# Second attention of a two-layer transformer kernel: row sums from extra columns of V, V once per batch, division in token order, row maxima two units ahead

## What was changed

- V is projected once per batch instead of once per unit. `v1_spread` lays it out by unit, each group's 32 columns holding the 8 columns of V of the head, and, at columns 16 or 17, a column of ones that GpSimd writes once ahead of the stage. Two buffers of V alternate by batch.
- The row sums come out of the product with V in rows of their own; the products `den1` and `den1_tail` are gone. Units 0 and 1 of a batch accumulate in bank 6, units 2 and 3 in bank 7.
- Each half of a batch's result is copied to SBUF, turned to token order (four transposes), divided there (`scale_result`, a reciprocal of 128x32 and one product), turned back when both halves are there (four transposes), copied, and multiplied with Wo. These four pieces (`extra`) are spread over the following units and use bank 5.
- The maxima run two units ahead and the projections three; VectorE's order of a unit is changed, and the additions of the maxima to q come first in it.
- The hardware loops over the batches are written out on TensorE, VectorE, ScalarE and GpSimd, and the moments of the next layer norm are taken for two batches ahead of the end.
- Weights of V are loaded without the zero columns, in eight transfers with runs of 32 bytes, and the experts' weight buffers lie elsewhere.

```diff
+def extra_of(u):
+
+    b, i = divmod(u, GH)
+    if i == 2 and 0 <= b < B:
+        return "turn", b, 0
+    if b > 0 and i in (0, 1, 3):
+        return ("turn", b - 1, 1) if i == 0 else ("back", b - 1, 0) if i == 1 else ("wo", b - 1, 0)
+    return None
+
...
         probt = carve(2, S)
-        vm = carve(GH, D)
-        vt = carve(GH, D)
+        vm = carve(2, GH, D)
+        vt = carve(2, GH, D)
...
-        o_raw = carve(S)
+        o_raw = carve(2, S)
+        o_tok = carve(QT, D)
         oT = carve(S)
...
+            for dst, src in ((wq1, a["Wq_slots"]), (wk1, a["Wk_slots"]), (own_group, a["tail_consts"])):
                 sp.dma_start(dst, src).then_inc(s["second_loaded"], 16)
+            for h in range(GH):
+                sp.dma_start(wv1.rearrange("p (g h d) -> p h g d", g=G1, h=GH)[:, h, :, :],
+                             a["Wv_heads"][:, h, :].rearrange("p (g h d) -> p h g d", g=G1, h=GH)[:, h, :, :]
+                             ).then_inc(s["second_loaded"], 16)
+                sp.dma_start(bv1.rearrange("p (g h d) -> p h g d", g=G1, h=GH)[:, h, :, :],
+                             a["bv_heads"].partition_broadcast(P).rearrange("p (h g e d) -> p h e g d", h=GH, g=G1, e=GH)[:, h, h, :, :]
+                             ).then_inc(s["second_loaded"], 16)
...
+            def extra_taken(kind, b, half):
+                if kind == "turn":
+                    pe.wait_ge(s["o_scaled"], 2 * b + half + 1)
+                elif kind == "back":
+                    pe.wait_ge(s["oT_copied"], b + 1)
+                else:
+                    pe.wait_ge(s["x3_done"], b + 1)
+
+            def kv1_proj(y):
+                b, h = divmod(y, GH)
+                if y > 0:
+                    pe.wait_ge(s["k1_split"], 2 * y)
+                if h == 1:
+                    pe.wait_ge(s["v1_dve"], 2 * b + 2)
+                if extra_of(y - 4) is not None:
+                    extra_taken(*extra_of(y - 4))
+                mm(ps[:, KB, 0:C], wk1[:, h, :], ctxT[:, b, :], start=True, stop=False)
+                last = mm(ps[:, KB, 0:C], neg_place[:], neg_row[:, b, :], start=False, stop=True)
+                if h == 0:
+                    pe.wait_ge(s["ctx1_ready"], b + 1)
+                    mm(ps[:, KB, 160:160 + D], cT[:, 0:P], wv1, start=True, stop=True)
+                    last = mm(ps[0:TAILS, KB, 160 + D:160 + 2 * D], cT[:, P:P + TAILS], wv1, start=True, stop=True)
+                last.then_inc(s["kv1_proj"], 1)
+
...
+            def pv1(u):
+                b, h = divmod(u, GH)
+                if h % 2 == 0 and b > 0:
+                    pe.wait_ge(s["o1_copied"], 2 * (b - 1) + h // 2 + 1)
+                pe.wait_ge(s["v1_dve"], 2 * b + 2)
+                pe.wait_ge(s["s1_taken"], (G1 + 1) * u + G1)
                 for g in range(G1):
-                    mm(ps[32 * g:32 * g + 32, 6, :], vm[:, h, 32 * g:32 * g + 32], probm[:, h % 2, g, :],
-                       start=(h == 0), stop=False)
-
-            def den1(h):
-                for g in range(G1):
-                    mm(ps[32 * g:32 * g + 32, 7, :], dim_in_group[:, h, :], probm[:, h % 2, g, :],
-                       start=(h == 0), stop=False)
-
-            def pv1_tail(u, h):
-                pe.wait_ge(s["v1_pool"], u + 1)
-                pe.wait_ge(s["s1_taken"], 2 + 5 * u + G1 + 1)
-                mm(ps[:, 6, :], vt[0:TAILS, h, :], probt[0:TAILS, h % 2, :], start=False, stop=(h == GH - 1))
-
-            def den1_tail(h):
-                mm(ps[:, 7, :], tails[0:TAILS, 1 + h, :], probt[0:TAILS, h % 2, :],
-                   start=False, stop=(h == GH - 1)).then_inc(s["pv1"], 1)
-
...
+                    mm(ps[32 * g:32 * g + 32, OB + h // 2, :], vm[:, b % 2, h, 32 * g:32 * g + 32],
+                       probm[:, u % 2, g, :], start=(h % 2 == 0), stop=False)
+
+            def pv1_tail(u):
+                b, h = divmod(u, GH)
+                pe.wait_ge(s["v1_pool"], b + 1)
+                pe.wait_ge(s["s1_taken"], (G1 + 1) * (u + 1))
+                mm(ps[:, OB + h // 2, :], vt[0:TAILS, b % 2, h, :], probt[0:TAILS, u % 2, :],
+                   start=False, stop=(h % 2 == 1)).then_inc(s["pv1"], 1)
+
+            def extra(kind, b, half, bank):
+                if kind == "turn":
+                    pe.wait_ge(s["o1_copied"], 2 * b + half + 1)
+                    for t in range(QT):
+                        last = tr(ps[:, bank, t * P:(t + 1) * P], o_raw[:, half, t * P:(t + 1) * P], ident)
+                    last.then_inc(s["turned"], 1)
+                elif kind == "back":
+                    pe.wait_ge(s["o_scaled"], 2 * b + 2)
+                    for t in range(QT):
+                        last = tr(ps[:, bank, t * P:(t + 1) * P], o_tok[:, t, :], ident)
+                    last.then_inc(s["backed"], 1)
+                else:
+                    pe.wait_ge(s["oT_copied"], b + 1)
+                    for t in range(QT):
+                        last = mm(ps[:, bank, t * P:(t + 1) * P], oT[:, t * P:(t + 1) * P], wo1[:], start=True, stop=True)
+                    last.then_inc(s["wo1"], 1)
+
+            def unit1(u):
+
+                z, y = u + 2, u + 3
+                now, ahead, next_one = 0 <= u < UNITS1, 0 <= z < UNITS1, 0 <= y < UNITS1
+                if now:
+                    scores1(u, 0)
+                    scores1(u, 1)
+                if ahead:
+                    max1(z, 0)
+                if next_one:
+                    q1_proj(y)
+                if now:
+                    scores1(u, 2)
+                if ahead:
+                    max1(z, 1)
+                if now:
+                    scores1(u, 3)
+                if next_one:
+                    kv1_proj(y)
+                if ahead:
+                    max1(z, 2)
+                if now:
+                    scores1(u, 4)
+                    pv1(u)
+                if ahead:
+                    max1(z, 3)
+                if now and extra_of(u) is not None:
+                    if next_one:
+                        pe.wait_ge(s["k1_split"], 2 * y + 2)
+                        pe.wait_ge(s["v1_dve"], 2 * (y // GH) + 2)
+                    elif extra_of(u - 1) is not None:
+                        extra_taken(*extra_of(u - 1))
+                    extra(*extra_of(u), KB)
+                if now:
+                    pv1_tail(u)
+                if ahead:
+                    rows1(z)
+
+            pe.wait_ge(s["second_loaded"], 16 * LOADS1)
...
             pe.wait_ge(s["xnT_done"], B + 1)
-            q1_proj(0, 0, 0)
...
-            q1_proj(1, 1, 0)
...
-            with pe.Fori(0, B - 1) as b:
-                unit1(b, 2, 2)
-                unit1(b, 3, 2)
-                unit1(b + 1, 0, 2)
-                unit1(b + 1, 1, 2)
-            unit1(B - 1, 2, 1)
-            unit1(B - 1, 3, 0)
-
-
+            for u in range(UNITS1):
...
+            def copy_result(b, half):
+                act.wait_ge(s["pv1"], GH * b + 2 * half + 2)
+                if b > 0:
+                    act.wait_ge(s["turned"], 2 * b + half - 1)
+                cp(o_raw[:, half, :], ps[:, OB + half, :]).then_inc(s["o1_copied"], 1)
+
+            def copy_oT(b, bank):
+                act.wait_ge(s["backed"], b + 1)
+                if b > 0:
+                    act.wait_ge(s["wo1"], b)
+                cp(oT, ps[:, bank, :]).then_inc(s["oT_copied"], 1)
+
+            def unit1(u):
+                y = u + 3
+                b, i = divmod(u, GH)
+                now = u >= 0
+                if now:
+                    exps1(u, 0)
+                    if i == 2:
+                        copy_result(b, 0)
+                    if i == 2 and b > 0:
+                        copy_oT(b - 1, KB)
+                    if i == 0 and b > 0:
+                        copy_result(b - 1, 1)
+                    exps1(u, 1)
+                    exps1(u, 2)
+                if y < UNITS1:
+                    q1_split(y)
+                if now:
+                    exps1(u, 3)
+                if y < UNITS1:
+                    k1_split(y)
+                if now:
+                    exps1(u, 4)
+
             act.wait_ge(s["b_slots_done"], 1)
...
+            def v1_spread(b):
+                dve.wait_ge(s["k1_split"], 2 * GH * b + 2)
+                if b > 1:
+                    dve.wait_ge(s["pv1"], GH * (b - 1))
+                for rows_of, o, n in ((slice(0, P), vm, 160), (slice(0, TAILS), vt, 160 + D)):
+                    for e in range(2):
+                        ins = tt(o[rows_of, b % 2, :, :].rearrange("p (k e) (g d) -> p e k g d", e=2, g=G1)[:, e, :, :, DH1 * e:DH1 * e + DH1],
+                                 ps[rows_of, KB, n:n + D].rearrange("p (g k e d) -> p e k g d", k=2, e=2, d=DH1)[:, e, :, :, :],
+                                 bv1[rows_of, :].rearrange("p (g k e d) -> p e k g d", k=2, e=2, d=DH1)[:, e, :, :, :], ALU.add)
+                    ins.then_inc(s["v1_dve"], 1)
...
+            def scale_result(b, half, bank):
```

(266 more changed lines are left out.)

136 lines of the change are left out of this document (38 added, 98 removed).

## The computation

```python
def _L1_xattn_ref(query, key, value, mask, Wq, bq, Wk, bk, Wv, bv, Wo, bo):
    # 16 heads of 8
    Q = _split_heads(query @ Wq + bq)
    K = _split_heads(key @ Wk + bk)
    V = _split_heads(value @ Wv + bv)
    scores = jnp.einsum('bhqd,bhkd->bhqk', Q, K) / jnp.sqrt(jnp.float32(HEAD_DIM))
    scores = jnp.where(mask == 0, jnp.float32(NEG), scores)
    attn = jax.nn.softmax(scores, axis=-1)
    out = jnp.einsum('bhqk,bhkd->bhqd', attn, V)
    out = out.transpose(0, 2, 1, 3).reshape(B, S, D)
    return out @ Wo + bo
...
x = x + _L1_xattn_ref(_layernorm(x, axis=-1), ctx_1024, ctx_1024, mask_Bx1x1xS2_ik0, ...)
x = x + _L1_ffn_ref(_layernorm(x, axis=-1), ...)
```

## Baseline

| | us |
|---|---|
| median of 3 executions | 1168.7 (1167.11 to 1169.11) |
| profiled execution, its own time | 1168.73 |
| span of its records | 1166.9 |
| TensorE busy (matrix products) | 1102.9 (95%) |
| VectorE busy | 692.1 (59%) |
| ScalarE busy | 586.1 (50%) |
| GpSimd busy | 180.8 (15%) |

### One profiled run, no edit

How to read it: one execution, slowest core, us unless ns; L and a number is a source line. 1 busy time by engine, 2 the same in 40 slices (tenths; PEclk the granted TensorE clock), 3 DMA queues, 4 the chain that set the end, 5 groups by cost and what they waited for, 6 DMA issues and landing times.

```text
span 1166.9 us, 19067 instructions
## 1 busy us (share of the span) xinstructions
PE 1102.9 (95%) x6880; PEld 737.6 (63%) x6880; DVE 692.1 (59%) x1433; ACT 586.1 (50%) x1186; POOL 180.8 (15%) x517
## 2 busy tenths in 40 slices
PE   1899999999999999999999988879999799999998
PEld 1566666666666766666666655644444478888887
DVE  5666666556666556666565656566777664444444
ACT  0466666656666656666566633145555432222222
POOL 4312111112111112111111100132223000000000
PEclk9999999999999999999999996588999889999999
DMA  6000000000000000000000011000000000000001
GB/s 151 1 2 1 1 1 1 2 1 1 1 1 1 1 1 1 1 1 2 1 1 1 1 42 44 1 1 1 0 0 0 1 1 20 19 19 19 19 20 37
DMA packets 18813, 12.17 MB, mean 10 GB/s; under 512 B 3649, under 2 KB 17841, under 8 KB 18737
## 3 DMA queue, kind: packets, MB, share of 16 engines
q1 hardware_dynamic: 15617, 9.58, 3.0%
q10 hardware_dynamic: 3120, 1.57, 0.5%
HBM read 10.10 MB, written 1.05 MB: 10 GB/s over the span
## 4 chain that ended last, share of the span: by engine, by line
PE 88%; DVE 8%; issue 2%; ACT 1%; DMA 1%; POOL 0%; SPq 0%; DVEq 0%; ACTq 0%
PE ps L497 16%; PE ps L458 12%; PE ps L471 11%; PE ps L762 7%; PE ps L479 4%; PE ps L754 4%; PE ps L756 4%; PE ps L755 4%; PE ps L400 2%; PE ps L401 2%; PE ps L402 2%; PE ps L437 2%; PE ps L625 2%; PE ps L643 2%; PE ps L664 1%
## 5 line engine op out<-in xcount | busy, mean ns | idle before, releaser
L1118 DVE TENSOR_REDUCE nmax<-ps 128x1 f32<-128x666 f32 x256 | 206.1, 847 | 94.6 <-PE ps L458 94.6
L819 ACT ACTIVATE prob<-ps,nmax 128x666 f32<-128x666 f32 x256 | 207.1, 819 | 11.5 <-DVE nmax L1118 11.5
L497 PE MATMUL ps<-pT,v 128*64 128x512 f32 x768 | 192.4, 609 | 0.7 <-DVE big L1137 0.7
L471 PEld LDWEIGHTS ps<-consts,prob 128*128 128x128 f32 x1024 | 110.0, 141 | 107.5 <-ACT prob L819 67.3
L1131 DVE COPY pT<-ps 128x512 f32<-128x512 f32 x128 | 88.5, 692 | 149.0 <-PE ps L471 149.0
L458 PE MATMUL ps<-qk 64*128 64x334 f32 x1536 | 155.8, 334 | 1.2 <-issue 0.8
L835 ACT COPY pT<-ps 128x512 f32<-128x512 f32 x128 | 74.9, 585 | 155.7 <-PE ps L481 155.7
L471 PE MATMUL ps<-consts,prob 128*128 128x128 f32 x1024 | 141.0, 280 | 4.3 <-DVE v L1105 4.0
L458 PEld LDWEIGHTS ps<-qk 64*128 64x128 f32 x1536 | 119.7, 189 | 36.3 <-issue 27.2
L1424 POOL COPY prob_tail<-prob 128x26 f32<-128x26 f32 x256 | 52.8, 206 | 401.5 <-ACT prob L819 401.5
L982 ACT ACTIVATE pT<-ps 128x512 f32<-128x512 f32 x64 | 38.2, 597 | 134.1 <-PE ps L756 127.6
(11 more groups left out here) (199 smaller groups left out, 1627.7 us busy)
## 6 DMA issues: line engine op xcount, KB each, us to landing
pT<-in_L_ffn_w_dram SPq DMA_DIRECT2D x8, 176.0 KB, 2.4
pT<-in_L_ffn_v_dram SPq DMA_DIRECT2D x8, 176.0 KB, 2.3
big<-in_L_xattn_Wkv_dram ACTq DMA_DIRECT2D x2, 512.0 KB, 9.9
pT<-in_L_ffn_w_dram SPq DMA_DIRECT2D x16, 64.0 KB, 2.3
out_dram<-big SPq DMA_DIRECT2D x4, 256.0 KB, 2.3
x<-in_x_dram SPq DMA_DIRECT2D x1, 768.0 KB, 10.5
big<-in_L_xattn_Wq_dram ACTq DMA_DIRECT2D x1, 512.0 KB, 5.8
wo<-in_L_xattn_Wo_dram SPq DMA_DIRECT2D x1, 512.0 KB
```

Source lines behind the costliest of these rows:

```text
L471: last = tr(ps[:, T0 + h, k * P:(k + 1) * P], prob[:, t % 3, h, k * P:(k + 1) * P], ident)
L497: last = mm(ps[DH0 * h:DH0 * h + DH0, PVB, :], v0[:, u // VP % 2, k, P * (u % VP) + DH0 * h:P * (u % VP) + DH0 * h + DH0], pT[:, u % 2, i, ...
L819: af(prob[:, t % 3, h, :].rearrange("p (c k) -> p c k", c=2), scores_view(h), ACT.Exp, bias=nmax[:, t % 3, h:h + 1], accum_out=den[:, t % ...
L1118: rd(nmax[:, t % 3, h:h + 1], scores_view(h), AX.XY, ALU.max, negate=True).then_inc(s["m_done"], 1)
```

## A guess before measuring

The prediction took TensorE to set the second attention's pace until VectorE's order takes over. 21 us from the units, 4.47 us from the gap and zero for start and end made 25.5 us less: 1143 us, range 1128 to 1156 us.

## Measured

Run time went down by 1.2%.

The changed kernel took 1155.7 us (median of 4, 1153.61 to 1156.4), against 1168.9 us (median of 4) for the kernel before beside it: a ratio of 0.9884, with a 95% interval of 0.9862 to 0.9905, or 13.2 us less. The profiled execution took 1156.39 us, with a span of 1154.6 us.

A forecast was written before the change was run, and what follows sets the result against it.

The forecast's parts named there:

- Each product that leaves TensorE counts in full, as TensorE sets the pace: Second attention: work removed from TensorE shortens a unit by its whole time, net 1.70 us, until VectorE's order takes over.
- 21 us: Second attention: the saving forecast over 16 units, at 1.3 us less a unit.
- A unit of 8.1 us: Second attention: forecast time of a unit, from 9.41 us, with 1.70 us net removed and 0.4 us lost again.
- The 0.4 us that was taken off the gain: Second attention, each unit: loss expected because VectorE's 1.41 us on q lies between the second and third maxima.
- The twelve transposes a batch at 0.175 us each: Second attention: transposes added on TensorE, forecast to cost 2.1 us a batch, or 0.53 us a unit.
- The gap of 4.47 us is a cost of the loops: At about the start of the second attention's loops: writing the loops out should take away this issue-only gap of 4.47 us.
- The longer start is given back by the last units and a shorter end: zero: Start and end of the second attention: the longer start from maxima two units ahead and the shorter final division together cost zero.

## Looking back

### Why the forecast held, and where its steps failed

The forecast was 1143 us with a range up to 1156 us; the time was 1155.7 us, 13.2 us less than before instead of 25.5 us. It lies just inside the range: two of the four executions, at 1156.39 and 1156.4 us, lie outside.

**The main cause.** The second attention's units became shorter because two things came together: the row sums left TensorE, and the waits that they had hidden left the chain, the last of them with the maxima two units ahead. From the first product with V to that of unit 15, the last, it takes 120.3 us instead of 146.0 us. About 6.9 us of this is a collision between VectorE and GpSimd that the new order escapes; of the other 19 us hardly any comes without both parts:

| row sums on TensorE | maxima ahead | us a batch of four units | us from the first product with V to that of unit 15 |
|---|---|---|---|
| all (kernel before) | one unit | 37.64 | 146.0 |
| a quarter (the kernel before with the others left out) | one unit | 37.81 | 147.0 |
| none (changed kernel, maxima one unit ahead) | one unit | 36.48 | 136.0 |
| as many products put back (changed kernel) | two units | 41.0 | 146.8 |
| none (changed kernel) | two units | 33.10 | 120.3 |

The last three kernels all escape the collision: in none of them does VectorE's instruction on q take more than 1.09 us. So with one unit of lead only some 3 of the 19 us are there (136.0 us), and with the products put back none (146.8 us).

With 60 of the 80 row sum products left out of the kernel before it took 1169.3 us, a ratio of 1.0009 (0.9997 to 1.0021); with products of their size put back into the changed kernel it took 1179.7 us, slower than before the change. With the maxima one unit ahead, and all else as changed, a unit took 9.12 us instead of 8.27 us, and the kernel 1163.6 us. V's projection once a batch, the division in token order and VectorE's new order were in every kernel of the last three rows and were not tried apart.

**Each product that leaves TensorE counts in full, as TensorE sets the pace.** This was the reasoning behind 21 us, and it fails as a reason, though the size is near. TensorE was busy all through the units, but the row sums stood beside 2.9 us of VectorE's work per unit (the fourth maximum, the q of a later unit, the addition of the maxima to q) that the next unit's scores wait for. Without them the stretch from the last maxima product to the next scores shrank only from 3.2 to 2.9 us, and TensorE stood idle for 1.52 us of it. In a fixed order of instructions a full engine hid the wait behind it. The clock added to it: between 850 and 860 us of the kernel before without most row sums, behind two units in which TensorE had waited, the granted clock was 0.83 instead of 1.00, and a q product took 1.71 us on the chain, at the lower level of 1.2 GHz, instead of 0.86 us. The Trainium skill, in "TensorE: Matmul & The Clock Gate", section "HAM oscillation — how this bites in real kernels", tells of a kernel in which TensorE's waits for DMA between bursts of products brought the slow clock back each time. The trace agrees in kind, with waits for VectorE, though the clock did not fall after every one: from 840 to 850 us, with as long a wait at its start, it stayed at 1.00. That the units' gain of 25.7 us comes so near to the 25.5 us forecast for them (21 us and 4.47 us for the gap) is luck: the second unit of lead, which was forecast as a cost alone, gave 15.7 us of it once the rest was changed (136.0 to 120.3 us).

**A unit of 8.1 us.** It was 8.27 us in a batch in the middle, and 8.0 us on average from the first product with V to that of unit 15. The 0.4 us that was taken off the gain was put down to VectorE's work on q between the maxima. In the chain of the kernel after it is ScalarE: two instructions that split q (1.26 us together) stand between the third and the fourth exponential, and the products with V wait for the fourth. That they set the unit is read from the chain alone; no run moved them.

**The twelve transposes a batch at 0.175 us each.** They took less: 0.43 to 0.44 us for four on the chain.

**The gap of 4.47 us is a cost of the loops.** It is not: with the loops written out and nothing else changed the gap stayed, and the kernel took 1166.5 us, a ratio of 0.9984 (0.9971 to 0.9997). The gap is VectorE's instruction that builds q from two operands in SBUF. It takes 0.75 us alone and took 6.29 us while GpSimd ran six instructions in a row, 4.92 us of them the additions of the output bias. With those additions made to one column of 128 it took 1.41 us, and the kernel before took 1161.2 us, 7.8 us less. The changed kernel escapes by its order: its instruction on q came at 785.86 us, when the additions (from 781.41, for 4.99 us) were nearly done, and took 1.09 us. The Trainium skill, in "SBUF — State Buffer", section "SBUF: two separate sides", says that an instruction of VectorE with two inputs in SBUF and a GpSimd instruction hold their shared ports in turn, each for all of its length. The traces agree and go further: VectorE was held over six of GpSimd's instructions in a row, not over one, and ended 0.54 us after the last of the additions.

**The longer start is given back by the last units and a shorter end: zero.** This is the term that was mis-sized, by 9.3 us. From the first q product to the first product with V it takes 29.5 us instead of 25.4 us (22.8 us with the maxima one unit ahead: the second unit of lead costs 6.7 us). From the product with V of unit 15 to the first expert product it takes 34.5 us instead of 29.35 us. There the last division stood behind ScalarE's square root and VectorE's normalisations of three batches; with it put ahead of them that stretch took 31.9 us. The rest of the 5.2 us is not settled. The traces show that the router's products for two batches, 3.58 us at the lower clock, now stand on the chain behind the division, in that run too, while in the kernel before they ran beside it; no run moved them back.

**A further 4.1 us lies ahead of the stage.** In the profiled executions the stage began at 749.36 us instead of 745.25 us, and 1.7 us of this stood already at 226 us, in the first attention (the same products at 227.66 and 225.97 us). With the same code ahead of it the stage began at 744.5, 746.3 and 746.81 us in the three kernels tried that start from the changed one, so the delay does not come with the change each time; its cause is open.

### What to carry to other kernels

Before taking work from a full engine, ask what the next wait behind that work is: in a fixed order the work may have hidden a chain on another engine, and then only work and wait together give time (37.64 us a batch with neither changed, 36.48 to 41.0 us with one, 33.10 us with both). A lead is paid for where the pipeline fills (6.7 us for one unit here), and work that is delayed past the last unit, like a division in parts, stands open at the end. A long gap at the head of a loop is not the loop's until the instruction in it has been looked at on every engine.

### What the runs showed of the hardware

- VectorE's instruction on 128x512 values with two operands in SBUF took 0.75 us alone, 1.41 us beside GpSimd's spreading of k, and 6.29 us beside a row of GpSimd instructions. VectorE's maxima, which read PSUM, took 0.81 us beside the same GpSimd work.
- Four products with 32 columns of weights and 512 columns of data took 1.00 us together, as long as one product with 104x128 weights and 512 columns of data (0.86 to 1.06 us).
- VectorE's reciprocal of 128x32 values, read from PSUM, took 0.35 us, against 0.94 us for one of 128x128 values in SBUF.
